# Four engines, one planned order: a decoder layer with its instruction orders exchanged

## The chip, the cores and the metric
The kernel runs on the 8 cores of one Trainium2 chip. Each core computes two of the 16 sequences, with no traffic between cores. The metric is device time in microseconds (us) of the slowest core; a time is the median of several runs.

## The reference
One decoder layer for x of 16 x 112 x 256 and a context of 16 x 375 x 256, all float32. Three sublayers, each followed by a layer norm of x plus the sublayer's output:

```
x = _layernorm(x + attn(x))         # linear attention: elu features of q and k (16 heads, 64 features),
                                    # kv = sum k_f v, attn = q_f kv / (q_f sum k_f); layer norm;
                                    # gelu(x w1) w2; layer norm
x = _layernorm(x + xattn(x, ctx))   # differential cross attention: 16 heads, two softmaxes of 375 keys each,
                                    # a1 - lam * a2, normed per head, Wp
x = _layernorm(x + ffn(x))          # rms norm, causal attention with rope (16 query, 4 key heads), rms norm,
                                    # 8 experts of 512, the 2 best of each token weighted
```

## The kernel before
A core holds its two sequences, A and B, each as a tile of 112 rows. The program of a sequence has these stages, and a step's name is the sequence, a dot and the step:

- linear: xT, k, q, v, kf, qf, kv, at, atT, wo, x1T, h0 to h3, w2_0 to w2_3, x2T, xq. TensorE's part of linear attention and its feed-forward part. On VectorE sum, stats, mean, dev and x are the norms; root1 to root3 on GpSimd are their inverse roots. rows0 and rows1 copy the norms' weights to all rows.
- keys: ctxT, xk, xv, the context's keys and values. SyncE's queue copies keys to a stacked tile (KS) by DMA.
- cross attention in two halves c = 0 and 1 of 16 maps each: stackc (products with a selection matrix, L1185 on QHL and sel), firstc.h (scores with queries in rows, L1405, for the maximum alone), mxc.h on VectorE (L973, the maximum of one first), hi and max (L980, L983), turnc.p (L1419, transposes 8 maxima), turnedc.p on ScalarE (L738, puts them into the stacked queries), scoresc.k (L1436, scores with keys in rows, maximum taken off), expc.k on ScalarE (L749), valuesc.g (L1449, probabilities by values), pvc_sb. turned0 needs hi and max of 8 maxima; scoresc.0 needs turnedc.0, scoresc.6 needs turnedc.1. A first waits for the maximum of the first but one before it (two PSUM banks).
- tail: out0, out1 (L1464), then rec, out_sb, diff, square, ms, subw, adw on VectorE, adT (L1468), wp (L1475), sum4, stats4, mean4, dev4, h1n, with rs_ms and rstd4 on GpSimd.
- causal: h1T (L1210), cqkv (L1486), cosine, kp, qp, kpT, qpT, cs0 to cs3 (L1507), cm and cx on VectorE (L1071 adds the mask, L1075 takes the maxima), cp on ScalarE (L782, exponentials of one cs), cpT (L1517) and cpT_sb (L788), cpv (L1528), cpvT, rca, ca, caT, cwo, x4, h2n, h2T, lg (the router's products).
- experts: 16 units m0 to m15. m0 to m4 work for A alone, m5 to m10 for both sequences, m11 to m15 for B alone. Each is up (L1185), th on ScalarE, hg and gu on VectorE, down (L1568) and acc on VectorE.

What sets the order: each engine's program is cut into steps by generators that `yield` a step's name. `together` (below) walks one list, ORDER, and lets the generator whose next step has that name emit its instructions. So the four lists TENSOR_ORDER, VECTOR_ORDER, SCALAR_ORDER and GPSIMD_ORDER are the program order of the engines. Each engine runs its instructions in this order and waits on semaphores where the data is not there; a step that waits holds all that stands behind it on its engine. SyncE's queue has its own fixed order. `idle` emits, for each entry of IDLE, that many transposes of the identity into an unused bank (L1194): they compute nothing.

```
def together(order, *ways):
    nxt = {}
    for way in map(iter, ways):
        nxt[next(way, None)] = way
    for stage in order:
        if stage in nxt:
            way = nxt.pop(stage)
            nxt[next(way, None)] = way
```

Of the kernel before, what the change touches and what calls it, by code (L numbers as in the profile page):

```python
# [140 lines left out]
A.scores0.0 A.scores0.1 A.first0.13 B.w2_2 A.scores0.2 A.first0.14 A.first0.15 B.w2_3 A.scores0.3 A.scores0.4 A.first1.0
A.first1.1 A.scores0.5 A.turn0.1 A.first1.2 A.values0.0 A.first1.3 A.scores0.6 A.first1.4 A.first1.5 A.scores0.7 A.scores0.8
A.values0.1 A.first1.6 A.scores0.9 A.scores0.10 A.first1.7 A.first1.8 A.scores0.11 A.values0.2 A.turn1.0 A.first1.9 A.first1.10
A.values0.3 A.first1.11 B.x2T A.first1.12 A.scores1.0 A.scores1.1 A.first1.13 B.xq0 A.scores1.2 A.first1.14 A.first1.15
A.scores1.3 B.xq1 A.scores1.4 A.scores1.5 A.out0 A.turn1.1 B.stack0 A.values1.0 A.scores1.6 A.scores1.7 B.first0.0 B.first0.1
A.scores1.8 A.values1.1 B.first0.2 B.first0.3 B.stack1 A.scores1.9 B.first0.4 B.first0.5 A.scores1.10 A.scores1.11 A.values1.2
B.first0.6 B.first0.7 A.adT0 A.values1.3 B.first0.8 A.wp0 B.first0.9 B.turn0.0 A.out1 B.first0.10 B.first0.11 B.scores0.0
B.scores0.1 idle1.0 B.scores0.2 B.scores0.3 B.first0.12 B.first0.13 B.first0.14 B.first0.15 A.adT1 B.scores0.4 B.scores0.5
B.first1.0 A.wp1 B.turn0.1 B.first1.1 B.values0.0 B.first1.2 B.scores0.6 B.scores0.7 B.first1.3 B.first1.4 B.scores0.8 B.values0.1
A.h1T B.first1.5 B.scores0.9 B.first1.6 A.cqkv0 A.cqkv1 B.first1.7 B.scores0.10 B.first1.8 B.scores0.11 B.values0.2 B.turn1.0  # L150
B.values0.3 A.kpT A.qpT B.first1.9 B.first1.10 B.scores1.0 B.scores1.1 A.cs0 B.scores1.2 B.scores1.3 A.cs1 A.cs2 B.first1.11
B.out0 A.cs3 A.cpT0 A.cpT1 B.scores1.4 B.first1.12 B.first1.13 A.cpT2 B.first1.14 B.first1.15 B.scores1.5 A.cpT3 B.turn1.1 A.cpv0
A.cpv1 B.values1.0 B.scores1.6 A.cpvT B.scores1.7 B.scores1.8 B.values1.1 A.caT B.scores1.9 B.scores1.10 B.scores1.11 A.cwo B.adT0
B.values1.2 B.values1.3 B.wp0 A.h2T B.out1 m0.up0 m0.up1 m0.up2 m0.up3 m1.up0 B.adT1 m1.up1 B.wp1 A.lg m1.up2 m1.up3 m0.down0
B.h1T m0.down1 B.cqkv0 B.cqkv1 m2.up0 m2.up1 m2.up2 B.kpT B.qpT m2.up3 B.cs0 B.cs1 m1.down0 B.cs2 m1.down1 B.cs3 B.cpT0 m3.up0
B.cpT1 m3.up1 m3.up2 B.cpT2 B.cpT3 m3.up3 B.cpv0 B.cpv1 m2.down0 m2.down1 B.cpvT m4.up0 B.caT m4.up1 B.cwo m4.up2 m4.up3 m3.down0
B.h2T m3.down1 B.lg m5.up0 m5.up1 m4.down0 m4.down1 m6.up2 m6.up3 m5.down0 m5.down1 m7.up0 m7.up1 m6.down0 m6.down1 m8.up2 m8.up3
# [1514 lines left out]
```

## Time and profile before
| | |
|---|---|
| median of 3 runs | 226.63 us (226.63 to 227.85) |
| the profiled execution | 226.82 us |
| span of its slowest core (core 5) | 225.1 us |
| spans of the 8 cores | 222.6 to 225.1 us |
| busy on core 5: TensorE products | 212.4 us (94%) |
| TensorE weight loads | 173.6 us (77%) |
| VectorE | 126.3 us (56%) |
| ScalarE | 97.8 us (43%) |
| GpSimd | 38.5 us (17%) |

PE is TensorE's products, PEld its weight loads, DVE VectorE, ACT ScalarE, POOL GpSimd, SP SyncE. A group of instructions has its source line, tiles (written <- read), shapes and count. Ends of products are modelled, so neighbours overlap in the rows and starts are the better marks. A float32 product leaves two records, a single-pass one (first, scores, stack) leaves one.

### The profile page before, as it was taken

Reading aid. Unit: us, or ns where it says so; the run is one execution under the profiler, and the core shown is the slowest. Engines: PE = TensorE matmul, PEld = TensorE weight load, DVE = VectorE, ACT = ScalarE, POOL = GpSimd, SP = SyncE. Lnnn points to the kernel's source line nnn. Section 1 sums busy time; section 2 is a strip of 40 time slices with the busy share of each in tenths; the row PEclk is TensorE's granted clock in tenths of the full one; section 3 lists DMA queues with packets and bytes.
Section 4 is the critical chain, followed back from the end, with each engine's and each line's share of the span. In section 5 each row is a group of like instructions: output and inputs, shape, how many; then the busy total and the mean of one; then the engine's idle time right before and its main releaser. Section 6 shows DMA issues by size and latency. Waiting matters only on the chain.

```text
span 225.1 us, 4117 instructions; the slowest of 8 cores (222.6 to 225.1 us)
## 1 busy us (share of the span) xinstructions
PE 212.4 (94%) x1605; PEld 173.6 (77%) x1605; DVE 126.3 (56%) x322; ACT 97.8 (43%) x228; POOL 38.5 (17%) x72
## 2 busy tenths in 40 slices
...
GB/s 130 262 316 294 175 91 3 1 0 22 131 209 266 293 133 17 262 3 1 3 1 0 281 1 86 197 194 100 268 1 0 26 256 135 147 210 69 3 0 41
DMA packets 9887, 26.05 MB, mean 116 GB/s; under 512 B 1870, under 2 KB 5906, under 8 KB 8332
## 3 DMA queue, kind: packets, MB, share of 16 engines
...
## 4 chain that ended last, share of the span: by engine, by line
PE 68%; issue 12%; DVE 10%; ACT 7%; POOL 1%; POOLq 0%
PE psum L1185 33%; PE psum L1568 8%; PE psum L1436 5%; PE psum L1405 4%; PE psum L1358 3%; PE psum L1449 3%; ACT QS L738 3%; PE psum L1210 2%; DVE MX L973 2%; PE psum L1507 2%; PE psum L1194 2%; DVE sel L832 1%; PE psum L1486 1%; DVE SM L1075 1%; PE psum L1419 1%
## 5 line engine op out<-in xcount | busy, mean ns | idle before, releaser
L973 DVE TENSOR_REDUCE MX<-psum 112x1 f32<-112x375 f32 x64 | 33.2, 543 | 9.6 <-PE psum L1405 9.4
L760 ACT ACTIVATE TH<-psum 128x448 f32<-128x448 f32 x16 | 8.7, 543 | 55.6 <-PE psum L1185 55.6
L1157 DVE SCALAR_TENSOR_TENSOR HG<-TH,psum 128x448 f32<-128x448 f32 x16 | 9.9, 620 | 35.0 <-ACT TH L760 35.0
L1185 PE MATMUL psum<-H2T,FF_RAW 128*128 128x112 f32 (+1 forms) x192 | 28.0, 302 | 0.0
L1185 PEld LDWEIGHTS psum<-H2T,FF_RAW 128*128 128x128 f32 x192 | 26.9, 191 | 0.6 <-ACT H2T L803 0.3
L749 ACT ACTIVATE STAGE<-psum 125x448 f32<-125x448 f32 x48 | 23.7, 540 | 4.1 <-PE psum L1436 3.4
L1405 PE MATMUL psum<-KS,QS 128*112 128x376 f32 x64 | 22.9, 400 | 0.8 <-DVE MX L973 0.5
L1436 PE MATMUL psum<-QS,KS 128*125 128x448 f32 x48 | 17.6, 416 | 1.4 <-ACT QS L738 0.9
L1185 PE MATMUL psum<-H2T,LATE_RAW 128*128 128x112 f32 x128 | 15.5, 275 | 0.0
L1405 PEld LDWEIGHTS psum<-KS,QS 128*112 128x112 f32 x64 | 10.7, 176 | 6.0 <-DVE MX L973 3.4
L1185 PEld LDWEIGHTS psum<-H2T,LATE_RAW 128*128 128x128 f32 x128 | 15.2, 192 | 0.2
L569 POOL TENSOR_TENSOR SMX<-SMX,MHALF 112x8 f32<-112x8 f32 (+1 forms) x6 | 8.0, 1330 | 39.3 <-DVE SMX L1015 31.2
L1185 PE MATMUL psum<-H2T,IN_RAW 128*128 128x112 f32 (+1 forms) x96 | 14.0, 300 | 0.0
L1185 PEld LDWEIGHTS psum<-H2T,IN_RAW 128*128 128x128 f32 x96 | 13.6, 191 | 0.5
L1436 PEld LDWEIGHTS psum<-QS,KS 128*125 128x125 f32 x48 | 8.3, 186 | 5.5 <-ACT STAGE L749 2.7
L738 ACT ACTIVATE QS<-psum,HEADS 32x224 fp32r<-32x224 f32 x32 | 11.4, 427 | 2.1 <-PE psum L1419 1.9
L1449 PE MATMUL psum<-STAGE,XV 125*32 125x112 f32 x384 | 12.3, 263 | 0.0
L1449 PEld LDWEIGHTS psum<-STAGE,XV 125*32 125x32 f32 x384 | 8.8, 109 | 3.6 <-issue 2.1
L633 POOL TENSOR_TENSOR RSTD<-VE,MHALF 112x1 f32<-112x1 f32 x2 | 1.2, 596 | 60.1 <-DVE VE L1173 60.1
L782 ACT ACTIVATE big<-big,SM 112x112 f32<-112x112 f32 x32 | 9.7, 377 | 2.9 <-DVE SM L1075 2.7
L729 ACT ACTIVATE QS<-psum,HEADS 128x448 fp32r<-128x448 f32 x16 | 9.4, 631 | 3.0 <-PE psum L1185 3.0
L677 ACT ACTIVATE TT<-psum 128x224 f32<-128x224 f32 x10 | 3.5, 355 | 16.2 <-PE psum L1210 16.2
...
## 6 DMA issues: line engine op xcount, KB each, us to landing
...
```

The source lines that it names most:

```text
L729: act.activation(QS[n % 2][:, :, j, :], PS[:, 2 * u + 1, 0:G * S].rearrange("p (g q) -> p g q", g=G), ACT.Copy, scale=HEADS[:, j:j + 1]).t ...
L738: ins = act.activation(QS[n % 2][maxrows, 2 * p:2 * p + 2, j, :], TB[q][maxrows, 0:2 * S].rearrange("p (g q) -> p g q", g=2), ACT.Copy, sc ...
L749: act.activation(PT[g % 2][:, kc, :], score_bank(u, c, k)[0:KT, 0:G * S], ACT.Exp).then_inc(pt_sb, 1)
L760: act.activation(TH[q % 2][:], PM[:, 2 * (q % 2), 0:EC * S], ACT.Tanh, scale=0.5).then_inc(tanh_sb, 1)
L782: ins = act.activation(v, v, ACT.Exp, bias=small(u, 112 + NKV * t + r))
L973: dve.tensor_reduce(MX[:, G * g + j:G * g + j + 1], MB[u][c][h % 2][0:S, 0:SK], AX, ALU.max, negate=True).then_inc(mx, 1)
L1157: dve.scalar_tensor_tensor(HG[q % 2][:], TH[q % 2][:], 1.0, gate, ALU.add, ALU.mult).then_inc(hg_sb, 1)
L1185: ins = pe.matmul(o, l, r, start=(t == 0), stop=(t == len(parts) - 1))
L1405: pe.matmul(MB[u][c][h % 2][0:S, 0:SE], QS[n % 2][:, g, j, :], KS[u][:, g % 2, 2 * c + g // 2, :], start=True, stop=True).then_inc(s_ps, 1)
L1436: pe.matmul(score_bank(u, c, k)[0:KT, 0:G * S], KS[u][:, g % 2, 2 * c + g // 2, kc * KT:(kc + 1) * KT], QS[n % 2][:, g].rearrange("p j q - ...
L1449: ins = pe.matmul(PM[rows_of[j], 3, g * S:(g + 1) * S], XV[u][:, kc, at:at + Q], PT[g % 2][:, kc, j * S:(j + 1) * S], start=(kc == 0), sto ...
L1568: ins = pe.matmul(PS[0:S, bank_of(q, unit.seqs[u]), 0:D], g[:, f, u, :], w2[:, chunk, :], start=(chunk == 0), stop=(chunk == EC - 1))
```

## The change
Only the four lists and IDLE differ. No instruction is added; the two transposes of idle1.0 are gone. Of TensorE's 341 steps 265 stand at another place in the list, of VectorE's 281 steps 173, of ScalarE's 159 steps 87, of GpSimd's 30 steps 2 (A.x2_bias and B.x_beta change places).

```diff
 TENSOR_ORDER = """
-A.xT A.k rows0 A.q A.v A.kf0 rows1 A.ctxT0 A.ctxT1 A.qf0 A.kv0 A.kv1 A.xk0 A.xk1 B.xT A.at0 A.at1 B.k B.q A.atT B.v A.wo B.kf0
...
+A.xT A.k A.q A.v rows0 A.kf0 rows1 A.ctxT0 A.ctxT1 B.xT A.qf0 A.kv0 A.kv1 A.xk0 A.xk1 A.at0 A.at1 B.k B.q A.atT B.v A.wo B.kf0
...
 SCALAR_ORDER = """
...
-B.exp0.8 B.exp0.9 A.cqkv_sb B.exp0.10 B.exp0.11 B.turned1.0 B.pv0_sb A.qpT_sb B.exp1.0 B.exp1.1 B.exp1.2 B.exp1.3 A.cp0 A.cp1
...
+B.exp0.9 A.qpT_sb B.exp0.10 B.exp0.11 B.turned1.0 A.cp0 B.pv0_sb B.exp1.0 A.cp1 B.exp1.1 B.exp1.2 A.cpT0_sb A.cp2 A.cpT1_sb A.cp3
...
-IDLE = {"idle1.0": 2}
+IDLE = {}
```

TensorE between A.wp1 (L1475) and A.cqkv (L1486), with A.h1T (L1210), before:

```order
L1475 MATMUL psum<-WpT,TTX 112x256
L1419 MATMUL psum<-ident,MHL 32x112 x2
L1405 MATMUL psum<-KS,QS 112x376
L1449 MATMUL psum<-STAGE,XV 32x112 x12
L1405 MATMUL psum<-KS,QS 112x376
L1436 MATMUL psum<-QS,KS 125x448 x2
L1405 MATMUL psum<-KS,QS 112x376 x2
L1436 MATMUL psum<-QS,KS 125x448
L1449 MATMUL psum<-STAGE,XV 32x112 x12
L1210 MATMUL psum<-ident,XN 128x112 x2
L1405 MATMUL psum<-KS,QS 112x376
L1436 MATMUL psum<-QS,KS 125x448
```

The same place of the change:

```order
L1475 MATMUL psum<-WpT,TTX 112x256
L1436 MATMUL psum<-QS,KS 125x448 x2
L1405 MATMUL psum<-KS,QS 112x376
L1419 MATMUL psum<-ident,MHL 32x112 x2
L1405 MATMUL psum<-KS,QS 112x376
L1449 MATMUL psum<-STAGE,XV 32x112 x12
L1210 MATMUL psum<-ident,XN 128x112 x2
L1405 MATMUL psum<-KS,QS 112x376
L1436 MATMUL psum<-QS,KS 125x448
L1405 MATMUL psum<-KS,QS 112x376
L1486 MATMUL psum<-f_wqkvT,TT 112x384 x2
```

A.h1T has seven products' steps fewer between it and A.wp1: B.first1.2 to 1.4, B.scores0.6 to 0.8 and B.values0.1 now follow it, while B.scores0.4, 0.5 and B.first1.0 stand behind A.wp1 instead of ahead of it.

VectorE in A's causal attention, masks (L1071) and maxima of the scores (L1075), before:

```order
L973 TENSOR_REDUCE MX<-psum 112x1
L1064 COPY KPT<-psum 32x112 x4
L973 TENSOR_REDUCE MX<-psum 112x1 x2
L1071 SCALAR_TENSOR_TENSOR big<-psum,MASK 112x448
L1075 TENSOR_REDUCE SM<-big 112x4
L1071 SCALAR_TENSOR_TENSOR big<-psum,MASK 112x448
L1075 TENSOR_REDUCE SM<-big 112x4
L1071 SCALAR_TENSOR_TENSOR big<-psum,MASK 112x448
L1075 TENSOR_REDUCE SM<-big 112x4
L1071 SCALAR_TENSOR_TENSOR big<-psum,MASK 112x448
L1075 TENSOR_REDUCE SM<-big 112x4
L973 TENSOR_REDUCE MX<-psum 112x1 x5
```

The same place of the change:

```order
L1071 SCALAR_TENSOR_TENSOR big<-psum,MASK 112x448
L1075 TENSOR_REDUCE SM<-big 112x4
L973 TENSOR_REDUCE MX<-psum 112x1 x2
L1071 SCALAR_TENSOR_TENSOR big<-psum,MASK 112x448
L1075 TENSOR_REDUCE SM<-big 112x4
L1071 SCALAR_TENSOR_TENSOR big<-psum,MASK 112x448
L1075 TENSOR_REDUCE SM<-big 112x4
L1071 SCALAR_TENSOR_TENSOR big<-psum,MASK 112x448
L973 TENSOR_REDUCE MX<-psum 112x1 x2
L1075 TENSOR_REDUCE SM<-big 112x4
L973 TENSOR_REDUCE MX<-psum 112x1 x4
L1001 RECIPROCAL SMX<-psum 112x16
```

Four of B's maxima (L973) stand between the first and the last of A's reductions.

ScalarE in A's causal attention, the exponentials cp (L782) and the copies cpT_sb (L788) with B's exponentials (L749), before:

```order
L776 ACTIVATE big<-psum 128x448
L749 ACTIVATE STAGE<-psum 125x448 x4
L782 ACTIVATE big<-big,SM 112x112 x8
L788 ACTIVATE big<-psum 112x448
L782 ACTIVATE big<-big,SM 112x112 x4
L788 ACTIVATE big<-psum 112x448
L782 ACTIVATE big<-big,SM 112x112 x4
L749 ACTIVATE STAGE<-psum 125x448
L788 ACTIVATE big<-psum 112x448 x2
L738 ACTIVATE QS<-psum,HEADS 32x2x112 x4
```

The same place of the change, from A.cp0 on:

```order
L782 ACTIVATE big<-big,SM 112x112 x4
L752 ACTIVATE PV<-psum 128x448
L749 ACTIVATE STAGE<-psum 125x448
L782 ACTIVATE big<-big,SM 112x112 x4
L749 ACTIVATE STAGE<-psum 125x448 x2
L788 ACTIVATE big<-psum 112x448
L782 ACTIVATE big<-big,SM 112x112 x4
L788 ACTIVATE big<-psum 112x448
L782 ACTIVATE big<-big,SM 112x112 x4
L749 ACTIVATE STAGE<-psum 125x448 x2
L788 ACTIVATE big<-psum 112x448 x2
L738 ACTIVATE QS<-psum,HEADS 32x2x112 x4
```

One of B's exponentials stood between the first cp and the last copy; now there are five, and B.pv0_sb (L752).

## Rows read from the trace of the kernel before

**Rows 1.** The page: the span, and TensorE's busy time, share and instructions.

```profile
span 225.1 us, 4117 instructions; the slowest of 8 cores (222.6 to 225.1 us)
...
PE 212.4 (94%) x1605; PEld 173.6 (77%) x1605; DVE 126.3 (56%) x322; ACT 97.8 (43%) x228; POOL 38.5 (17%) x72
```

**Rows 2.** Cores: span and mean granted clock of core 2.

```profile
core 2: 222.8 us, clock 0.996
```

**Rows 3.** Stretches: window, length, busy us of each engine (count), clock, DMA.

```profile
44.00:52.00 8.00, 7.82 (x38) 6.58 (x39) 3.46 (x11) 2.04 (x5) 2.09 (x4) 0.79 0.00 0
52.00:90.00 38.00, 37.57 (x371) 28.98 (x370) 28.60 (x71) 29.24 (x68) 4.59 (x7) 1.00 0.52 159
90.00:126.60 36.60, 32.80 (x325) 20.62 (x323) 28.47 (x74) 29.61 (x77) 6.73 (x8) 1.00 0.17 60
126.60:217.70 91.10, 91.07 (x603) 82.41 (x602) 42.56 (x108) 18.82 (x48) 5.63 (x8) 1.00 0.32 115
```

**Rows 4.** Waits of TensorE from 90 to 127 us: total, times, longest.

```profile
PE psum L1436 <- ACT QS L738: 0.9, 2, 0.6
PE psum L1210 <- DVE XN L1094: 0.7, 1, 0.7
```

**Rows 5.** The chain that ended last: start, length, work.

```profile
101.29 0.42 PE psum L1210 x2
...
108.12 1.02 PE psum L1507 x2
109.17 0.64 DVE big L1071
...
113.39 0.62 DVE SM L1075
...
117.43 0.93 PE psum L1528 x8
...
125.81 0.41 PE psum L1210 x2
```

**Rows 6.** Timeline of TensorE, firsts among h and w2 products: start, length.

```profile
54.58 0.40 PE L1405 MATMUL psum<-KS,QS 128*112 128x376 f32 x1
54.82 1.04 PE L1185 MATMUL psum<-TT,FF_RAW 128*128 128x112 f32 x8
...
66.52 0.50 PE L1405 MATMUL psum<-KS,QS 128*112 128x376 f32 x2
66.86 1.02 PE L1358 MATMUL psum<-FF_RAW,HT 128*112 128x256 f32 x4
```

**Rows 7.** Timeline of TensorE around B.stack1, B.turn0.0 and A.out1.

```profile
85.48 1.00 PE L1185 MATMUL psum<-QHL,sel 128*128 128x112 f32 x8
86.31 0.42 PE L1436 MATMUL psum<-QS,KS 128*125 128x448 f32 x1
...
90.46 0.36 PE L1419 MATMUL psum<-ident,MHL 112*32 112x112 f32 x2
90.65 0.60 PE L1464 MATMUL psum<-ident,PV 128*112 128x128 f32 x4
91.01 0.68 PE L1405 MATMUL psum<-KS,QS 128*112 128x376 f32 x2
```

**Rows 8.** Timeline of VectorE: A.sum4 and A.h1n.

```profile
97.44 0.41 DVE L1026 TENSOR_TENSOR X<-psum,X 112x256 f32<-112x256 f32 x1
...
99.98 0.35 DVE L1041 TENSOR_SCALAR XN<-XN,SMX 112x256 f32<-112x256 f32 x1
```

**Rows 9.** Timeline of VectorE: five maxima in a row.

```profile
113.92 2.68 DVE L973 TENSOR_REDUCE MX<-psum 112x1 f32<-112x375 f32 x5
```

**Rows 10.** Timeline of ScalarE: two cp, an exponential, a turn.

```profile
110.48 2.41 ACT L782 ACTIVATE big<-big,SM 112x112 f32<-112x112 f32 x8
...
115.95 0.53 ACT L749 ACTIVATE STAGE<-psum 125x448 f32<-125x448 f32 x1
...
117.47 1.43 ACT L738 ACTIVATE QS<-psum,HEADS 32x224 fp32r<-32x224 f32 x4
```

More of the change, by code:

```diff
@@ L141 @@
[L141 to L157, printed above, removed]
@@ new lines @@
+A.values1.2 A.adT0 A.values1.3 B.first0.8 B.first0.9 A.wp0 A.out1 B.turn0.0 B.stack1 B.first0.10 B.scores0.0 B.scores0.1
+B.first0.11 B.first0.12 B.first0.13 B.first0.14 A.adT1 B.scores0.2 B.first0.15 B.scores0.3 A.wp1 B.scores0.4 B.scores0.5
+B.first1.0 B.turn0.1 B.first1.1 B.values0.0 A.h1T B.first1.2 B.scores0.6 B.first1.3 A.cqkv0 A.cqkv1 B.first1.4 B.first1.5
+B.scores0.7 B.scores0.8 B.values0.1 B.scores0.9 B.first1.6 B.first1.7 A.kpT B.scores0.10 A.qpT B.scores0.11 B.values0.2 A.cs0
+B.turn1.0 B.values0.3 B.first1.8 B.first1.9 A.cs1 B.scores1.0 B.scores1.1 A.cs2 A.cs3 B.scores1.2 B.first1.10 B.first1.11 A.cpT0
@@ new lines @@
+A.cpT1 B.first1.12 B.first1.13 B.first1.14 B.first1.15 B.scores1.3 B.scores1.4 B.out0 A.cpT2 A.cpT3 B.turn1.1 B.scores1.5 A.cpv0
+A.cpv1 B.values1.0 B.scores1.6 A.cpvT B.scores1.7 B.scores1.8 B.values1.1 A.caT B.adT0 B.scores1.9 B.scores1.10 B.scores1.11 A.cwo
+B.values1.2 B.wp0 B.values1.3 A.h2T B.out1 m0.up0 m0.up1 m0.up2 m0.up3 m1.up0 B.adT1 m1.up1 B.wp1 m1.up2 m1.up3 A.lg m0.down0
+B.h1T m0.down1 B.cqkv0 B.cqkv1 m2.up0 m2.up1 m2.up2 B.kpT B.qpT m2.up3 B.cs0 B.cs1 B.cs2 m1.down0 B.cs3 B.cpT0 m1.down1 B.cpT1
```

78 lines of the change are left out of this document (43 added, 35 removed).

## The prediction

> **What bounds the kernel now.** I read the page first. The slowest core spans 225.1 us and its execution took 226.82 us, so 1.7 us lie around the span; the median of the runs is 226.63, and the sum below is made against 226.82. TensorE shows a product in flight for 212.4 us [rows 1]. Next the table by stretches [rows 3]: from 126.6 to 217.7 us TensorE is busy 91.07 of 91.10 us, so no order can shorten that stretch, only begin it sooner. From 52 to 90 it is busy 37.57 of 38 us. From 90 to 126.6 it is busy 32.80 of 36.60: 3.8 us of true idle time, while VectorE works 28.5 us and ScalarE 29.6 us of the 36.6, neither full. The waits there [rows 4] name ScalarE's and VectorE's results one after another, which is what a latency chain looks like, and the chain of waits [rows 5] shows which one: A's causal attention. A.h1T begins at 101.29 us, A.cs0 at 108.12, VectorE masks and reduces from 109.17 to 114.01 without a break, the products with V (A.cpv) begin at 117.43, A.h2T at 125.81, and the full stretch follows. **The question is therefore when A.h2T starts**; everything before it is the same set of products in both orders, less two idle transposes.
>
> The clock takes its share too: from 44 to 52 us the mean granted clock is 0.79 [rows 3], a piece at 1.2 GHz among 2.4 GHz. Core 2, which has no such fall in mid-kernel and a mean clock of 0.996, spans 222.8 us [rows 2], the slowest 225.1 [rows 1]: the fall costs about 2.3 us on a core that has it. Ahead of it TensorE turned sparse, and around it (A.w2_0 to B.wo) both orders have the same products in the same sequence. I leave it where it is: 0.
>
> **Switches between kinds: about 0.** Sort TensorE's steps into single-pass products (first, scores, stack), the small tiled ones (values, cpv) and the rest: the old list changes between these 92 times, and so does the new one. A switch has a price: one lone first among h products takes from 54.58 to 54.82, 0.24 us, two in a row from 66.52 to 66.86, 0.17 us each [rows 6], so at most 0.07 us. Even ten switches that no count shows would be 0.7 us; I take 0. Between finer kinds (first against scores) a few changes go, and nothing in these rows prices them above zero.
>
> **From the start to 52 us: 0.** rows0 moves behind A.q and A.v, B.xT and init move ahead, lam0 and lam2 move ahead of A.den, so A.xk_hi waits behind lam1 for about 1 us. The first products still follow each other on TensorE, and the keys' copies to the stacked tile, which A.xk_hi releases, are wanted only at the first "first", 30 us later. Without that cover the delay would cost 1 us. The bounds are +1 and -0.2 (the 0.18 us idle in 44 to 52 [rows 3]).
>
> **From 52 to 90 us: -0.4.** The new order issues A.first in pairs with two or more other steps between pairs, so each pair finds its maxima done (0.54 us each, from the five in a row [rows 9]). The idle time there is only 0.43 us [rows 3]; I take all of it. The other bound is +1, as much as a stretch with the same partners and a worse order could wait.
>
> **From A.out1 to A.h2T, leg by leg.** Old times are from out1's end at 91.01.
> 1. *Ahead of A.out1: -1.0.* B.stack1 and B.turn0.0 move behind it. stack1 takes 85.48 to 86.31, the turn 90.46 to 90.65 [rows 7].
> 2. *out1 to A.h1T: 10.3 us become 9.2, -1.1.* Moved behind h1T: three firsts (0.17 each), three scores (0.2 to 0.25 each) and values0.1 (0.7), and the two idle transposes (0.2) vanish, 2.1 us together; stack1 and the turn come in with 1.0. That leaves -1.1. A wait takes the place of another here. VectorE needs from 97.44 to 100.3 us for A.sum4 to A.h1n [rows 8], and after A.wp1 TensorE now has only some 2 us of products ahead of A.h1T, where it had over 4: it stands for about 1 us, and B.first1.2 and B.scores0.6 stand behind. The waits for the turned maxima (0.9 us [rows 4]) shrink by as much, since stack1 now lies behind B.turn0.0 and values0.0 and h1T behind B.turn0.1.
> 3. *h1T to cs0: 6.8 us become 6.6, -0.2.* kpT and qpT are asked for four to six steps sooner, and ScalarE is no longer in a turn when qpT ends.
> 4. *cs0 to the end of cx3: 5.9 us become 7.8, +1.9.* VectorE's order now puts B.mx1.8, mx1.9, mx1.10 and mx1.11 between cx0 and cx3, where nothing stood before: 4 x 0.54 [rows 9] = 2.2, less 0.3 that cs0 to cm0 took longer before (1.05 us).
> 5. *cx3 to cpv0: 3.4 us become 4.7, +1.3.* On ScalarE pv0_sb and exp1.0 stand ahead of cp1, then exp1.1 and exp1.2 ahead of cpT0_sb and cp2, and exp1.3 and exp1.4 ahead of the last two copies, where one exponential stood after cp3. Each is 0.53, each cp 1.2 us (eight in 2.41) [rows 10]. cp3 can start 1.5 us after cx3 rather than 0.8 (+0.7), and one more exponential follows it (+0.5 with the queue).
> 6. *cpv0 to A.h2T: 8.4 us become 8.3, -0.1.* The same steps; only B.adT0 and B.wp0 trade places with others.
>
> Sum: -1.0 -1.1 -0.2 +1.9 +1.3 -0.1 = +0.8, with -0.4 from 52 to 90: **226.8 + 0.4 = 227.2 us**. The sum's bounds: if the four maxima and the exponentials all fall into idle time, legs 4 and 5 are 0 and the time is 224.0; if leg 2's gain does not come and leg 5 doubles, it is 229.6.
>
> Behind A.h2T, B.lg moves from ahead of m5.up0 to inside m6.down, and VectorE does B's choice of experts between m6.gu and m8.hg. m7.down0 comes some 3.9 us after B.lg and needs m7.gu, which is done after about 3 us, so no wait. A.out moves far ahead of B.out_mv; it ran beside GpSimd's root before: 0.
>
> Here the Trainium skill reads the profile otherwise. Perfetto Trace Analysis, section Identifying the Most-Contended Engine, says that busy time of products overrates how full TensorE is and that weight-load busy time is the better measure. Weight loads fill 20.62 of 36.6 us from 90 to 126.6, against 82.41 of 91.1 later [rows 3]; at the later density the former would need 22.8 us, a headroom of 13.8 us where busy time shows 3.8, and 28.98 us of loads from 52 to 90 would leave 6 us more. By the rule a new order could reach some 210 us; by the idle time no less than 222.4.
>
> **Rivals.**
> - *The inserted work is free* (24%): VectorE idles 8 us and ScalarE 7 us of the 36.6, and if the maxima and exponentials land there, the earlier start of A's chain is kept: 224.0, at the far end 222.4 with all of the 3.8, 0.43 and 0.18 us of idle time gone. Against it: they stand in the queue ahead of the chain's own steps, and a queue does not skip.
> - *TensorE's idle time is not its headroom* (2 of those 24): the products themselves run closer together, and 221 or less comes out; the full stretch's 0.905 of load density is the only row for it. The skill's rule on weight loads is this case.
> - *ScalarE's queue locks with TensorE's* (16%), slower: exp1.2 stands ahead of A.cpT0_sb and waits for B.scores1.2, which stands behind A.cs3, which waits for VectorE's cm1. It decides once cs3 ends later than exp1.1. By my legs cs0 starts 15.8 us after out1, and the four cs (0.8 each), turn1.0, values0.3, two firsts and two scores (1.7 together) end at 20.7; on ScalarE turned1.0 (1.43), two cp (1.2 each), pv0_sb and two exponentials (0.53 each) run from 17.1 to 22.4 [rows 10]. So 1.7 us of late maxima are enough. Every further us goes into A.h2T at full price; leg 5 then costs twice (+1.3) and leg 2's wait for h1n (1 us) is not repaid: 229.5.
> - *The clock falls a second time* (4%), because the two idle transposes are gone and TensorE waits at 92 to 95 us. That costs what the first fall does, 2.3 us: 229.5. Against it: stack1 now fills that place.
> - *The change does nothing*: the same switches, and waits only moved. That is inside my forecast.
>
> **Numbers.** My forecast (within 1%, about what a measurement of this kernel can tell from no change, 2.3 us) has 56%, its own range 225 to 228.6. Range for 8 in 10: 223.9 to 229.5, from the free case to the locked one. Faster by over 1%: 24%; within 1%: 56%; slower: 20%.
>
> **What would show it.** In the new profile: A.out1's end about 1.4 us sooner; A.h1T waiting some 1 us for VectorE's XN; the four masks and reductions spread over 7 us, not 5; A.cpv near 118; A.h2T near 126.2; from there to the end the same 91 us. I am wrong if idle time from 90 to A.h2T falls under 2.5 us (free case) or passes 5.5 us (locked), or if the piece at 1.2 GHz is missing on all cores or comes twice.

## The result and the profile after

The changed kernel takes 228.73 us in the median, the kernel before 227.0 in the same session: a ratio of **1.0062, 95% interval 1.0033 to 1.0091**, which is 1.4 us slower. Some executions run slow on a whole die whatever the kernel (one of the change's eight, 249.36 us): they count in the medians given here and in no ratio. The forecast was 227.2 us, within 1%. The page and the cores of the changed kernel's profiled execution (229.23 us):

```profile
span 227.4 us, 4113 instructions; the slowest of 8 cores (223.2 to 227.4 us)
...
PE 212.7 (94%) x1603; PEld 174.5 (77%) x1603; DVE 125.1 (55%) x322; ACT 97.7 (43%) x228; POOL 38.7 (17%) x72
```

```profile
core 1: 223.7 us, clock 0.996
...
core 5: 225.2 us, clock 0.990
...
core 7: 227.4 us, clock 0.981
```

Core 7 ends last. Most cores also fall to half clock behind their last product, where TensorE has nothing left to do; that fall is left out of what follows. Core 5 has the half-clock piece of [rows 3] too, at 46.4 us, and was the slowest core of [rows 1]; core 1 has none before its last product. On core 5, with stretches cut at the same places as far as A.h2T, which moved from 125.81 [rows 5] to 125.47 (length, then busy us and count of PE, PEld, DVE, ACT, POOL, the clock, DMA share and GB/s):

```profile
44.00:52.00 8.00, 7.89 (x38) 6.70 (x39) 3.28 (x10) 3.14 (x7) 2.21 (x4) 0.79 0.00 0
...
52.00:90.00 38.00, 36.93 (x369) 29.11 (x368) 29.24 (x73) 28.30 (x66) 4.64 (x7) 1.00 0.53 162
90.00:125.50 35.50, 31.89 (x321) 20.32 (x318) 27.16 (x72) 28.95 (x75) 6.83 (x8) 1.00 0.14 50
```

TensorE stands idle for 3.6 us from 90 us to A.h2T where it stood for 3.8 [rows 3], and for 1.07 us from 52 to 90 where it stood for 0.43. The middle was moved about, not emptied. Its marks on TensorE of core 5 (start, length, engine, line, tiles, shapes, and in brackets the idle time before with what ended it):

```profile
89.63 0.60 PE L1464 MATMUL psum<-ident,PV 128*112 128x128 f32 x4
...
91.94 0.47 PE L1436 MATMUL psum<-QS,KS 128*125 128x448 f32 x1 [0.45 <-ACT QS L738]
...
98.80 0.49 PE L1210 MATMUL psum<-ident,XN 112*128 112x112 f32 x2 [0.71 <-DVE XN L1041]
...
105.33 1.01 PE L1507 MATMUL psum<-KPT,big 128*112 128x448 f32 x2
...
117.19 0.96 PE L1528 MATMUL psum<-big,CV 112*32 112x448 f32 x8
...
125.47 0.41 PE L1210 MATMUL psum<-ident,XN 112*128 112x112 f32 x2 [0.61 <-DVE XN L1094]
```

A.out1 comes 1.0 us sooner than in [rows 7], A.h1T 2.5 sooner than in [rows 5] and waits 0.71 us for VectorE, A.cs0 2.8 sooner; then the causal block gives most of it back. The loss is elsewhere. TensorE's first products on core 7:

```profile
6.07 2.47 PE L1185 MATMUL psum<-TT,IN_RAW 128*128 128x112 f32 x16
10.49 1.98 PE L1185 MATMUL psum<-IN_RAW,TT 128*112 128x256 f32 x4 [1.95 <-DMA IN_RAW<-in_w_qkvT]
12.27 2.57 PE L1185 MATMUL psum<-ACC,ident 112*112 112x460 f32 x4
14.77 1.12 PE L1185 MATMUL psum<-PD_RAW,HT 64*112 64x256 f32 x8
```

A.k and A.q run in one piece, and A.v (x4 at 10.49) finds its weights not landed. rows0 (ACC, ident), which filled this wait in the old order, stands behind A.v. There, on core 5 of the kernel before, rows0, A.q, A.v and A.kf0 follow each other without a wait:

```profile
7.80 1.81 PE L1185 MATMUL psum<-ACC,ident 112*112 112x460 f32 x4
9.45 1.04 PE L1185 MATMUL psum<-TT,IN_RAW 128*128 128x112 f32 x8
10.33 1.03 PE L1185 MATMUL psum<-IN_RAW,TT 128*112 128x256 f32 x4
11.29 1.12 PE L1185 MATMUL psum<-PD_RAW,HT 64*112 64x256 f32 x8
```

In the change A.q waits for its own weights too, on four of the eight cores. On core 5:

```profile
7.83 1.15 PE L1185 MATMUL psum<-TT,IN_RAW 128*128 128x112 f32 x8 [1.01 <-DMA IN_RAW<-in_w_qkvT]
9.63 1.12 PE L1185 MATMUL psum<-IN_RAW,TT 128*112 128x256 f32 x4 [0.65 <-DMA IN_RAW<-in_w_qkvT]
```

Both waits together are 1.05 to 2.01 us over the cores, and at most 0.18 us in the kernel before. On core 7 the clock also falls here, from 10.6 us on, right behind the wait:

```profile
8.00:20.00 12.00, 10.00 (x47) 6.05 (x48) 2.77 (x5) 4.41 (x10) 7.40 (x12) 0.86 0.99 302
```

A.v's four products take 1.98 us here and 1.12 on core 5, rows0's four 2.57 and 1.71. A.kf0 starts at 14.77, on the other seven cores at 11.5 to 12.5, and in the kernel before at 10.3 to 11.3. Core 7 falls a second time at 48.1 us. That makes it 2.2 us longer than core 5, whose span is the old one within 0.1. In four of the seven executions behind the ratio the slowest core has a mean clock of 0.981 or less, as core 7 has.

### The profile page after: what moved, and what is told of

It is laid out like the page before. It is cut to its first block, busy times and chain, and to the rows that moved or that the text cites. A ratio compares the mean times of both kernels' runs of the same rounds, so it can differ in the third digit from the quotient of the medians.

```text
span 227.4 us, 4113 instructions; the slowest of 8 cores (223.2 to 227.4 us)
## 1 busy us (share of the span) xinstructions
PE 212.7 (94%) x1603; PEld 174.5 (77%) x1603; DVE 125.1 (55%) x322; ACT 97.7 (43%) x228; POOL 38.7 (17%) x72
## 4 chain that ended last, share of the span: by engine, by line
PE 64%; issue 12%; DVE 11%; ACT 5%; DMA 3%; POOL 2%; SPq 2%; POOLq 0%; DVEq 0%; ACTq 0%
PE psum L1185 33%; PE psum L1568 8%; PE psum L1405 4%; PE psum L1436 3%; PE psum L1358 3%; PE psum L1449 3%; DMA IN_RAW<-in_w_qkvT 3%; DVE MX L973 2%; PE psum L1210 2%; PE psum L1507 1%; PE psum L1486 1%; POOL SMX L569 1%; PE psum L1234 1%; SPq L465 1%; PE psum L1528 1%
## 5 line engine op out<-in xcount | busy, mean ns | idle before, releaser
L973 DVE TENSOR_REDUCE MX<-psum 112x1 f32<-112x375 f32 x64 | 32.9, 541 | 8.3 <-PE psum L1405 7.7
L749 ACT ACTIVATE STAGE<-psum 125x448 f32<-125x448 f32 x48 | 23.7, 540 | 2.0 <-PE psum L1436 1.5
L1405 PE MATMUL psum<-KS,QS 128*112 128x376 f32 x64 | 21.9, 390 | 1.5 <-DVE MX L973 1.3
L1405 PEld LDWEIGHTS psum<-KS,QS 128*112 128x112 f32 x64 | 10.8, 175 | 7.1 <-DVE MX L973 4.5
L1449 PE MATMUL psum<-STAGE,XV 125*32 125x112 f32 x384 | 12.5, 263 | 0.0
L782 ACT ACTIVATE big<-big,SM 112x112 f32<-112x112 f32 x32 | 9.7, 378 | 1.5 <-DVE SM L1075 1.5
```

Of the source, the lines that this page charges most:

```text
L749: act.activation(PT[g % 2][:, kc, :], score_bank(u, c, k)[0:KT, 0:G * S], ACT.Exp).then_inc(pt_sb, 1)
L782: ins = act.activation(v, v, ACT.Exp, bias=small(u, 112 + NKV * t + r))
L973: dve.tensor_reduce(MX[:, G * g + j:G * g + j + 1], MB[u][c][h % 2][0:S, 0:SK], AX, ALU.max, negate=True).then_inc(mx, 1)
L1405: pe.matmul(MB[u][c][h % 2][0:S, 0:SE], QS[n % 2][:, g, j, :], KS[u][:, g % 2, 2 * c + g // 2, :], start=True, stop=True).then_inc(s_ps, 1)
L1449: ins = pe.matmul(PM[rows_of[j], 3, g * S:(g + 1) * S], XV[u][:, kc, at:at + Q], PT[g % 2][:, kc, j * S:(j + 1) * S], start=(kc == 0), sto ...
```

## The experiments

Spans and starts swing by a microsecond with the landing of the weights, and the clock falls on some cores and not on others. So two readings are kept apart below: the ratio, and **legs** between marks of TensorE, medians over the eight cores of each profile, worked out from the starts in the traces. The names are those of the steps (line numbers are one higher in the experiments' kernels); an edit is to the TensorE list where nothing else is said. In us:

| leg | before | change | experiment 1 | experiment 8 |
|---|---|---|---|---|
| A.k to A.kf0 | 4.76 | 6.23 | 4.83 | 5.00 |
| A.kf0 to A.h0 | 20.34 | 19.45 | 19.45 | 19.45 |
| B.ctxT0 to A.out1 | 46.40 | 44.17 | 45.44 | 44.15 |
| A.out1 to A.h1T | 10.57 | 9.17 | 9.17 | 9.16 |
| A.h1T to A.cs0 | 6.90 | 6.53 | 6.53 | 6.53 |
| A.cs0 to the end of A.cx3 | 5.88 | 8.01 | 8.00 | 8.00 |
| A.cx3 to A.cpv0 | 3.39 | 3.84 | 3.84 | 3.84 |
| A.cpv0 to A.h2T | 8.42 | 8.28 | 8.28 | 8.27 |
| A.h2T to the last product | 94.08 | 94.65 | 94.65 | 94.07 |

The third leg is 1.1 to 1.4 us longer on a core whose clock falls in it, and 2.6 us longer where the fall lasts twice as long (experiment 7, core 4); its median hides how many did.

**1. rows0 ahead again.** The changed kernel, rows0 where it was:

```diff
-A.xT A.k A.q A.v rows0 A.kf0
+A.xT A.k rows0 A.q A.v A.kf0
```

> The change with one step moved back on TensorE alone: rows0 ahead of A.q and A.v again. Theory A (the start): A.v asks for its weights at 8.7 us, before they have landed, stands up to 1.9 us, and on some core this starts a second piece at 1.2 GHz; with rows0 back, A.v starts at about 10 us on all cores without a wait, no core has two such pieces, and the slowest core is about 1.5 us faster than in the change: 227.2 us, ratio to before 1.001 (0.998 to 1.004). Theory B (the middle or the tail holds the loss, the start only shifts it): the time stays at 228.4 or more, ratio 1.006.

Measured: 0.9972 (0.9951 to 0.9993), 226.59 us. One step's place is worth 2.0 us (1.0062 less 0.9972): 1.4 in the leg to A.kf0, the rest perhaps the early falls, of which this profile has none. But this profile shows what the change's own did not. On core 0 the clock falls at 43.5 us and again at 94.7:

```profile
90.00:94.50 4.50, 3.65 (x20) 2.33 (x18) 4.06 (x13) 4.17 (x10) 1.64 (x1) 1.00 0.76 291
94.50:98.20 3.70, 3.66 (x12) 2.48 (x11) 2.83 (x11) 1.98 (x5) 0.12 (x1) 0.54 0.00 0
```

TensorE was busy for 3.65 of the 4.5 us before. Out1 to h1T takes 9.96 us on this core against 9.17, so this fall costs 0.8.

**2. The mirror.** The kernel before, rows0 moved behind A.v:

```diff
-A.xT A.k rows0 A.q A.v A.kf0
+A.xT A.k A.q A.v rows0 A.kf0
```

> The kernel before with one step moved on TensorE alone: rows0 behind A.v, as the change has it. Theory A: A.v waits for its weights from about 8.7 us on, some core gets a second piece at 1.2 GHz in many executions, ratio to before 1.004 to 1.010. Theory B: the wait is absorbed by the slack ahead of A.at0, ratio 1.000 to 1.002. In addition rows0_sb stands ahead of A.k_sb on ScalarE in this kernel, so A.kf0 comes late by up to 1.5 us more; if that shows in A.kf0's start, it is to be taken off the difference.

Measured: 1.0128 (1.0103 to 1.0153), 230.13 us. The leg to A.kf0 is 7.28 us, 2.5 longer; all later legs are those of the kernel before. This is not a pure mirror of experiment 1. ScalarE's list was left as it was, with its copy of rows0's result (L654) ahead of the copy of A.k (L684), which A.kf0 reads. ScalarE, then TensorE's A.kf0, on core 1:

```profile
11.74 1.00 ACT L654 ACTIVATE ROW<-psum 112x460 f32<-112x460 f32 x2 [3.62 <-PE psum L1186]
12.63 0.36 ACT L684 ACTIVATE HT<-psum 128x224 f32<-128x224 f32 x1
```

```profile
13.13 1.12 PE L1186 MATMUL psum<-PD_RAW,HT 64*112 64x256 f32 x8 [1.43 <-ACT HT L684]
```

A.kf0 waits 1.43 us for it on every core, and on none in the change, whose ScalarE list has A.k_sb first. That leaves about 1.1 of the 2.5 us for the waits for weights, the size that the change shows.

**3. Old orders behind A.h2T as well.** Experiment 1, and from A.h2T on the old lists of TensorE, VectorE and ScalarE:

```diff
-m2.up3 B.cs0 B.cs1 B.cs2 m1.down0 B.cs3 B.cpT0 m1.down1 B.cpT1
+m2.up3 B.cs0 B.cs1 m1.down0 B.cs2 m1.down1 B.cs3 B.cpT0 m3.up0 B.cpT1
...
```

> The change with rows0 ahead of A.q and, from A.h2T on, the old orders of TensorE, VectorE and ScalarE. On every core the stretch from A.h2T to the last product is 0.57 us longer in the change (94.65 against 94.09). Theory A: that is the new tail's own (waits for QP and for the masks of B, and lg's place), and it goes: 0.5 to 0.6 us below e1, so 226.5 to 226.7, ratio to before 0.999. Theory C: it comes from the state in which the middle leaves the engines, then this equals e1.

Measured: 0.9967 (0.9947 to 0.9986), 226.05 us. The last leg is 94.08 again, so the new tail is what costs 0.57 us, on every core alike. Which of its steps cost it is not taken apart: on core 4 of the change B's transposes of QP wait 0.14 us and a product on GU 0.12, and the kernel before has neither. The time barely shows it: on core 3 of this profile the clock falls at 45.1 and at 92.9 us, and in 6 of its 12 timed runs the slowest core has a mean clock of 0.981 or less, as one with two falls has.

**4. The weights sooner.** The changed kernel, SyncE's issue of A.v's weights ahead of B's x:

```diff
-            sp.dma_start(X[1][:], io["x"][1, :, :]).then_inc(x_loaded[1], 16)
             sp.dma_start(W["w_qkvT"][:, :, 2 * D:3 * D], w_qkv[:, :, 2 * D:3 * D]).then_inc(v_loaded, 16)
+            sp.dma_start(X[1][:], io["x"][1, :, :]).then_inc(x_loaded[1], 16)
```

> The change with two DMA issues exchanged on SyncE's queue: A.v's weights ahead of B's x. Theory A: the weights land some 0.5 us sooner (one issue takes 0.5 us), A.v's wait shrinks by as much, from 0.9 to 1.9 us to 0.4 to 1.4, and second pieces at 1.2 GHz become rarer: 227.5 to 228.2 us, ratio 1.002 to 1.005. Theory B: no effect, 1.006.

Measured: 1.0031 (1.0009 to 1.0054), 227.98 us. The leg to A.kf0 goes from 6.23 to 5.79 us. The weights land between 8.5 and 10.5 us, in the median of the cores at 9.2, where the change has 8.9 to 10.5 and 9.6. So a third of the loss can be had here; rows0 back in its place gives all of it.

**5. The wait filled with empty work.** The changed kernel, with ten idle transposes ahead of A.v's wait:

```diff
                 yield f"{AB[u]}.v"
+                if not u:
+                    for _ in range(10):
+                        pe.transpose(PM[:, 0, 0:P], ident[:], ident[:])
                 pe.wait_ge(v_loaded, 16)
```

> The changed kernel with ten transposes of the identity on TensorE ahead of A.v's wait for its weights, so that the engine has work while it waits. Nothing else differs. Theory A (the wait for the weights and the clock that falls on it are two costs, and the fall is the larger one where it happens): no core shows a half-clock piece at 10 to 12 us any more, the cores keep one at 44 to 49 us or none, A.kf0 still starts at 11.5 to 13 us since the weights land no earlier, and the time is 227.5 to 228.3 where the changed kernel has 228.7. Theory B (the wait is all of it, the early fall was one core's chance): a half-clock piece comes at 10 to 12 us on some core as before, and the time stays at 228.3 to 229.

Measured: 1.0032 (1.0000 to 1.0064), 228.13 us. The leg to A.kf0 is 6.34 us, as without them, and no core falls at 10 to 12 us, where one of eight did in the change. One falls at 19.3 us instead (core 5), and two at 95 and 96. Both theories kept the wait, and the leg shows it; A.q's wait is not filled and is 0.7 to 1.3 us on four cores. Whether the early fall costs as well, theory A's point, this run does not show: the intervals of this run and of the change overlap (the difference is 0.7 us), and one core in eight is too few to tell its absence from chance.

**6. The idle transposes, taken out of the kernel before.**

```diff
-B.scores0.1 idle1.0 B.scores0.2
+B.scores0.1 B.scores0.2
...
-IDLE = {"idle1.0": 2}
+IDLE = {}
```

> The kernel before without its two idle transposes (idle1.0, behind B.scores0.1 on TensorE). Theory A (they kept TensorE's clock up at 92 to 95 us, and the second half-clock piece that the changed kernel with rows0 first shows at 92.9 and 94.7 us on some cores comes of their being dropped): on one to three of the eight cores of the profile a half-clock piece begins at 91 to 95 us besides the one at 44, and more of the timed cores than the 7 of 232 of the kernel before have a mean clock under 0.984; the time is 227.2 to 228.2 against 226.9. Theory B (the new order makes the second fall, not the missing transposes): no piece past 50 us, mean clocks as before, time 226.6 to 227.1.

Measured: 1.0015 (0.9985 to 1.0046), 227.27 us; no core of the profile falls past 50 us, and 2 of 80 timed cores have a mean clock under 0.984 (5 of 216 in the kernel before). The clock speaks for theory B: in the old order the two transposes show no use. The time lies where theory A had it, 0.2 us above theory B's, but the interval takes in no change at all.

**7. The idle transposes, put into the new order.** Experiment 3, with

```diff
-B.scores0.0 B.scores0.1 B.first0.11
+B.scores0.0 B.scores0.1 idle1.0 B.first0.11
...
-IDLE = {}
+IDLE = {"idle1.0": 2}
```

> The changed kernel with rows0 ahead of A.q and with the old orders of TensorE, VectorE and ScalarE from A.h2T on (226.05 when it ran so), and now with the two idle transposes back, behind B.scores0.1. Theory A (the second fall comes of the missing transposes): no half-clock piece past 50 us on any core, at most 2 of 96 timed cores with a mean clock under 0.984 (8 of 96 without them), and the slowest core one with a single fall: 225.4 to 225.9. Theory B (the transposes are work on TensorE's path and the fall is the order's): the piece at 92 to 95 us stays on one core in eight, out1 to A.h1T 9.3 instead of 9.17 us, time 226.1 to 226.4.

Measured: 0.9953 (0.9925 to 0.9982), 225.87 us. Out1 to h1T is 9.16 us, so the transposes cost nothing there. 1 of 96 timed cores is under 0.984; in experiments 1 and 3, without them, 16 of 192. The profiles agree. Of the 40 cores with the new middle and no transposes (the change, experiments 1, 3, 4 and 5) four fall between 92 and 97 us, and of the 40 with them (experiments 7, 8, 10, 11 and 12) none; in the old order none falls there, with or without. With experiment 6 this points to the new order *and* the missing transposes together. The counts are small, and the time does not separate the two kernels (0.9953 and 0.9967).

**8. The fall at 44 us.** Experiment 7, with five more idle transposes ahead of B.ctxT0, which waits 0.58 us for VectorE:

```diff
-A.xv2 B.at0 B.at1 B.ctxT0
+A.xv2 B.at0 B.at1 idle0.0 B.ctxT0
...
-IDLE = {"idle1.0": 2}
+IDLE = {"idle0.0": 5, "idle1.0": 2}
```

> The kernel of the third of these runs with five more idle transposes ahead of B.ctxT0 on TensorE, where it waits 0.58 us for VectorE at 42.4 us before the clock falls at 43 to 45 us. Theory A (the fall at 44 us needs that wait): most cores show no half-clock piece at all, spans are 222.6 to 222.9 as those of cores without a fall have been, and the time is 224.3 to 224.9. Theory B (the fall at 44 us is of the thin products of at1, ctxT and xT behind it, or of the chip's load, and a half microsecond more of work does not hold it): five or six of eight cores fall at 43 to 49 us as before, time 225.5 to 226.2. If the transposes push B.ctxT0 back, its start moves from 42.9 to 43.2 us and the time grows by up to 0.3.

Measured: **0.9890 (0.9850 to 0.9929), 224.53 us, the fastest kernel of the study.** The place on core 0 of experiment 3, whose clock falls at 45.3 us, and then on core 1 of this one, TensorE's timeline:

```profile
43.03 0.59 PE L1235 MATMUL psum<-ident,CTX_RAW 125*128 125x125 f32 x3 [0.58 <-DVE XV L884]
```

```profile
42.30 0.74 PE L1195 MATMUL psum<-ident 128*128 128x128 f32 x5
```

The stretch from 44 to 52 us there (core 0) and here (core 1):

```profile
44.00:52.00 8.00, 8.00 (x39) 6.54 (x38) 3.27 (x9) 3.97 (x8) 2.22 (x5) 0.79 0.00 0
```

```profile
44.00:52.00 8.00, 8.00 (x47) 6.34 (x47) 4.09 (x11) 4.25 (x10) 2.27 (x5) 1.00 0.00 0
```

Both are busy for all 8.00 us, one with 39 products at a mean clock of 0.79, the other with 47 at 1.00. No core of this profile falls ahead of its last product, and of 48 timed cores one is under 0.9925, against 113 of 216 of the kernel before in the same session:

```profile
core 1: 222.3 us, clock 1.000
...
core 5: 222.1 us, clock 1.000
```

In all profiles together the clock falls between 43 and 50 us on 43 of the 72 cores without the five transposes and on none of the 40 with them (experiments 8 to 12). The B.ctxT0 they precede starts no later (43.03 in the median of the cores, 42.98 in experiment 3).

**9. The kernel before, its clock held.** The same five transposes at the same place of the old order.

```diff
-A.xv2 B.at0 B.at1 B.ctxT0
+A.xv2 B.at0 B.at1 idle0.0 B.ctxT0
...
-IDLE = {"idle1.0": 2}
+IDLE = {"idle0.0": 5, "idle1.0": 2}
```

> The kernel before with five idle transposes more, ahead of B.ctxT0 on TensorE, where it waits 0.58 us for VectorE at 43.4 us. Theory A (the wait lets the clock fall at 44 us whatever the order, and the old order is otherwise what its two undisturbed cores showed): no core shows a half-clock piece, every span is 222.6 to 223.1 us, and the time is 224.7 to 225.2, a ratio of 0.990 to 0.992. Theory B (the transposes hold the clock only in the new order, whose products behind B.ctxT0 stand closer): half-clock pieces stay on three or more of eight cores and the time stays at 226.5 to 227.

Measured: 0.9936 (0.9912 to 0.9961), from four executions of 225.3 to 225.8 us. No core of the profile falls. Theory A, with a miss of 0.5 us in the size.

**10. The change, its clock held.** Both groups of transposes in the changed kernel, all else as the change has it.

```diff
-A.xv2 B.at0 B.at1 B.ctxT0
+A.xv2 B.at0 B.at1 idle0.0 B.ctxT0
...
-B.scores0.0 B.scores0.1 B.first0.11
+B.scores0.0 B.scores0.1 idle1.0 B.first0.11
```

> The changed kernel as it is, with A.q and A.v ahead of rows0 and its own orders to the end, and with both groups of idle transposes: five ahead of B.ctxT0 and two behind B.scores0.1. Theory A (the change is worth what its undisturbed cores show, 1.4 us lost at the start, 1.8 won up to B's first products, 0.3 won up to A.h2T, 0.6 lost behind it, and the rest of its loss was the clock): no half-clock piece past 40 us; spans 223.2 to 224.0 us; about one core in eight or fewer still falls at 10 to 20 us while A.v waits for its weights; the time is 225.5 to 226.2, 0.6 to 1.2 above the kernel before with the same transposes. Theory B (the new order of the middle is the costly part): the legs from out1 to A.h2T come out longer than in the kernel before with the same transposes, and the time is 226.5 or more.

Measured: 0.9997 (0.9972 to 1.0022), 226.77 us; no core of the profile falls. The time is 0.6 us above theory A's, and both marks of theory B came: 226.5 or more, and A.out1 to A.h2T longer than in experiment 9 (35.82 us, 35.17 there). Its conclusion does not follow, since the leg ahead of A.out1 is 0.9 us shorter: from B.ctxT0 to A.h2T the new order is 0.2 us faster.

Against experiment 9 the ratio is 0.6% up, 1.4 us. This is not yet the orders alone. In 5 of the 11 executions behind the ratio the slowest core still has a mean clock of 0.99, as one with a fall has; where it fell is not on record. They took 227.0 to 228.5 us. The six others took 226.3 to 226.5 us, against 225.3 to 225.8 in experiment 9, where no slowest core is under 0.995. **With no fall of the clock in them, the new orders cost 0.9 us, 0.4%.**

**11. B's four maxima behind A's reductions.** Experiment 8, VectorE's list alone:

```diff
-A.cm0 A.cx0 B.mx1.8 B.mx1.9 A.cm1 A.cx1 A.cm2 A.cx2 A.cm3 B.mx1.10 B.mx1.11 A.cx3
+A.cm0 A.cx0 A.cm1 A.cx1 A.cm2 A.cx2 A.cm3 A.cx3 B.mx1.8 B.mx1.9 B.mx1.10 B.mx1.11
```

> The fastest kernel so far (224.53: the changed one with rows0 first, the old orders from A.h2T on and both groups of idle transposes), with the four reductions B.mx1.8 to B.mx1.11, which the change puts between A.cx0 and A.cx3 on VectorE, moved behind A.cx3. Only VectorE's order differs. Theory A (VectorE's work of this stretch is the path up to B.hi1.1, and A.cpv0 stands behind B.scores1.5, which needs it: where the four stand does not matter): A.cs0 to the end of cx3 8.0 to 6.0 us, cx3 to A.cpv0 3.8 to 5.8, A.h2T where it was within 0.1, time 224.4 to 224.7. Theory B (the four reductions are on A's path at their full 2.1 us, as the fourth leg of the forecast had it): A.h2T 1.5 to 2 us sooner, time 222.6 to 223.2. Theory C (B's side is late instead): TensorE waits for B's maxima and the time grows to 225 to 225.5.

Measured: 1.0044 (1.0029 to 1.0058), 228.05 us, 3.5 us slower than experiment 8. Cs0 to cx3 takes 7.22 instead of 8.00 us, and cx3 to A.cpv0 6.79 instead of 3.84. Theory C's direction, and worse than it said. From A.out1 to A.h2T it is 2.1 us (37.91 and 35.80); the rest goes with falls of the clock, for in 8 of the 9 executions behind the ratio the slowest core has a mean clock of 0.98. On core 2, TensorE first in this kernel, then in experiment 8:

```profile
108.09 0.62 PE L1437 MATMUL psum<-QS,KS 128*125 128x448 f32 x1
110.80 0.89 PE L1406 MATMUL psum<-KS,QS 128*112 128x376 f32 x2 [2.08 <-DVE MX L974]
111.52 0.64 PE L1518 MATMUL psum<-ident,big 112*112 112x112 f32 x5
```

```profile
108.30 0.65 PE L1437 MATMUL psum<-QS,KS 128*125 128x448 f32 x1
108.78 0.50 PE L1406 MATMUL psum<-KS,QS 128*112 128x376 f32 x2
109.13 0.55 PE L1518 MATMUL psum<-ident,big 112*112 112x112 f32 x4
```

B.first1.10 (L1406) needs the bank that B.mx1.8 frees, and A.cpT0 (L1518) stands behind it on TensorE. VectorE does all of A's reductions first, and A's own next step is held by B's: it starts 2.4 us later than with the maxima in between. VectorE meanwhile waits for A.cs1:

```profile
106.64 0.62 DVE L1072 SCALAR_TENSOR_TENSOR big<-psum,MASK 112x448 f32<-112x448 f32 x1 [1.25 <-PE psum L1508]
```

These 1.25 us are what two of the four maxima filled. The wait on TensorE brings a fall of the clock as well on two of the eight cores, at 110.9 and 111.9 us.

**12. A's products ahead too.** Experiment 11, with

```diff
-A.cpT2 A.cpT3 B.turn1.1 B.scores1.5 A.cpv0 A.cpv1 B.values1.0
+A.cpT2 A.cpT3 A.cpv0 A.cpv1 B.turn1.1 B.scores1.5 B.values1.0
```

and A.cpv_sb ahead of B.turned1.1 on ScalarE.

> The kernel with the four reductions behind A.cx3, and besides A.cpv0 and A.cpv1 ahead of B.turn1.1 and B.scores1.5 on TensorE, and A.cpv_sb ahead of B.turned1.1 on ScalarE, so that nothing of B's maxima stands ahead of the causal block's products. Theory A (the order alone bound A's path): cx3 to A.cpv0 3.8 us or less with A.cs0 to cx3 at 6.0, A.h2T 1 to 2 us sooner, and since B's last scores and values then come later, the time falls by only 0.3 to 1.0, to 223.5 to 224.2. Theory B (TensorE is full here, and what goes behind A's products stands ahead of something else that ends the stretch): A.h2T sooner but B.out1 and B.h1T later, time 224.3 to 225.

Measured: 1.0134 (1.0103 to 1.0166), 230.39 us, 5.9 above experiment 8. Cx3 to cpv0 is 6.79 as in experiment 11, and TensorE now waits there for the copy of cpT3 with nothing in front to do; cpv0 to A.h2T grows from 8.19 to 9.63. TensorE on core 2:

```profile
117.51 0.96 PE L1529 MATMUL psum<-big,CV 112*32 112x448 f32 x8 [1.07 <-ACT big L789]
```

Both theories expected A.h2T sooner; counted from A.out1 it is 3.5 us later than in experiment 8. In the profile the clock also falls at 112 us on three of the eight cores. B's turn was not what held A.cpv0.

## Why the prediction was right, and where it was not

The time came out 1.5 us above the forecast and inside its range, partly by luck: errors at both ends and in the middle cancelled. Point by point, with the legs of experiments 9 and 10 where the clock would blur them:

- **Start to 52 us: 0. This step failed.** It named the move of rows0, priced only the wait of A.xk_hi, and said that TensorE's first products still follow each other. They do, into waits for the weights of A.q and A.v: +1.5 us in the leg to A.kf0 (4.76 to 6.23; 5.00 to 5.89 in experiments 9 and 10, as the landing varies). The landing of the weights has no term in the prediction. The old order hid it behind rows0, so hardly any wait stood in the profile before: a step that moves away from between two products has to be priced with the landing time of what the second one reads. And A.kf0 to A.h0 gave back 0.89 us (20.34 to 19.45), which was not seen either. A.at0's wait for VectorE's KVB, 0.51 us in experiment 9, is gone on seven cores of experiment 10; another 0.3 us is a price of switches, below. The two add up to +0.6 us, or to 0.0 by experiments 9 and 10, inside the bounds of +1 and -0.2: that is luck, as neither was in the forecast.
- **Switches between kinds: 0.** Counted by wrong kinds. The list was sorted by passes, and products of 64 rows were counted with those of 128. TensorE's starts of B.kf0, A.xv0 and B.qf0 and of A.x1T behind them, in experiment 9 (old order), then in experiment 10 (new), core 1:

```profile
27.08 1.12 PE L1186 MATMUL psum<-PD_RAW,HT 64*112 64x256 f32 x8
28.13 1.13 PE L1186 MATMUL psum<-KV_RAW,CTXT 128*125 128x256 f32 x4
29.18 1.15 PE L1186 MATMUL psum<-HT,PD_RAW 64*128 64x112 f32 x16
30.27 0.49 PE L1211 MATMUL psum<-ident,X1E 112*128 112x112 f32 x2
```

```profile
27.77 1.12 PE L1186 MATMUL psum<-PD_RAW,HT 64*112 64x256 f32 x8
28.73 1.04 PE L1186 MATMUL psum<-HT,PD_RAW 64*128 64x112 f32 x16
29.70 1.13 PE L1186 MATMUL psum<-KV_RAW,CTXT 128*125 128x256 f32 x4
30.67 0.41 PE L1211 MATMUL psum<-ident,X1E 112*128 112x112 f32 x2
```

  The same three steps take 3.19 us where they alternate (64, 128, 64 rows) and 2.90 where the two of 64 stand together: 0.1 us a step. That the switch is the cause is a reading of these rows; no run varies it alone.
- **52 to 90 us and ahead of out1: -0.4 and -1.0.** Together -0.9 (45.07 to 44.18, clock held). The move of stack1 and the turn paid as forecast, the -0.4 did not come: idle time there rose from 0.43 to 1.07 us.
- **Out1 to h1T: -1.1.** -1.4, and A.h1T's wait for XN was there with 0.71 us against 1 foretold. Right.
- **h1T to cs0: -0.2.** -0.4. Right.
- **cs0 to cx3: +1.9.** +2.1, the size right, the reason only in part. With the four maxima gone from between (experiment 11) 1.3 of the 2.1 us stay. VectorE's wait of 1.25 us for A.cs1 has that size: TensorE now has B.turn1.0, B.values0.3 and two firsts between A.cs0 and A.cs1, where it had two scores. The maxima cost 0.8, since two of them fill this wait.
- **cx3 to cpv0: +1.3.** +0.45. This term was mis-sized. ScalarE starts cp3 0.8 us after cx3's end (114.17 less 113.34), no later than the forecast had it in the old order, and not 1.5: cp2 is well under way when cx3 ends.

```profile
112.73 0.61 DVE L1075 TENSOR_REDUCE SM<-big 112x4 f32<-112x448 f32 x1
```

```profile
112.63 1.22 ACT L782 ACTIVATE big<-big,SM 112x112 f32<-112x112 f32 x4
...
114.17 1.22 ACT L782 ACTIVATE big<-big,SM 112x112 f32<-112x112 f32 x4
115.29 0.96 ACT L749 ACTIVATE STAGE<-psum 125x448 f32<-125x448 f32 x2
```

  (VectorE's last reduction, then ScalarE's cp2, cp3 and two of B's exponentials, the changed kernel, core 5.)
- **cpv0 to h2T: -0.1.** -0.14. Right.
- **Behind h2T: 0.** +0.57 on every core, gone with the old lists (experiment 3). Only B.lg's move was looked at; the steps of B's causal attention among the experts' products, which moved too, were called the same 91 us with no row read for them. This term failed as well.

From B.ctxT0 to A.h2T the forecast said +0.4 us and the orders give -0.2. With the start (+1.5 -0.9) and the tail (+0.6) that makes +0.9 by the legs, or +0.3 with the start of experiment 10's own profile (+0.9 -0.9). Executions without a fall of the clock differ by 0.9 us, and the slowest cores of the two profiles by 1.0 (223.6 and 224.6). So the orders account for about 0.9 of the 1.4 us that the change lost; the other 0.5 is the clock's part, by difference, and no run splits it further. The outcome was right because a missed loss at both ends met a missed gain in the middle.

The forecast named its own test: wrong if the piece at 1.2 GHz comes twice. On core 7 it did. Of the rivals:

- *The clock falls a second time* (4%): this happened. On core 7 of the change the first of two falls came behind the wait for weights, not at 92 to 95 us; at that place the clock fell in experiments 1, 3 and 5, where the transposes are missing too. Its price was too high. The 2.3 us were read off two cores' spans, [rows 1] and [rows 2], which also differ in when their weights landed. By the third leg the fall at 44 us costs 1.1 to 1.4 us, the one at 94.7 us 0.8.
- *The inserted work is free* (24%): true of half of it, and it did not decide.
- *ScalarE's queue locks* (16%): not seen; A.cx3 to A.cpv0 grew by 0.45 us, not by twice 1.3.
- *TensorE's idle time is not its headroom*: no order here came near. The best kernel takes 224.53 us with its clock held, 2.1 above the 222.4 that the prediction drew from idle time; from A.out1 to A.h2T its weight loads (the second pair) are as sparse as in [rows 3]:

```profile
87.00:123.03 36.03, 32.31 (x326) 21.01 (x324) 27.81 (x73) 29.00 (x76) 6.83 (x8) 1.00 0.19 54
```

  The Trainium skill's rule (Perfetto Trace Analysis, section Identifying the Most-Contended Engine) would leave it 13 us there (21.01 over the density of 0.905 is 23.2). This is an estimate from the weight loads alone; the section asks for the products' share of peak rate beside them, which the prediction did not work out, and its own 13.8 and 6 us less make 207 us, not 210. No kernel here showed any of this headroom, which speaks against the rule as a forecast of this case and does not refute it.

## What to carry to other kernels

Before pricing a moved step, ask what it covered: a step between two products may be there for a transfer, and a profile in which a wait is covered shows no wait. In a queue that two chains share, work of the other chain that frees a buffer belongs between the steps of the first, and moving it behind can hold both (experiment 11, A.h2T 2.1 us later and the time 3.5 us longer). And where one core in two shows a fall of the clock behind a wait of half a microsecond, a few empty products in that wait are worth trying before any new order: five transposes brought the old kernel 0.6%, and with the new middle, the old ends and two more transposes 1.1%.

## What the chip showed beyond expectation

- TensorE's clock fell to half 0.7 to 3 us behind waits of only 0.45 to 0.6 us, after stretches in which it was still busy for four fifths of the time (3.65 of 4.5 us, experiment 1). The same waits passed without a fall on other cores. On 108 of the 216 timed cores of the kernel before the mean clock was that of one fall; with five transposes of 0.74 us together it was so on 1 of 80 (experiments 8 and 9), and on 7 of 88 in experiment 10, where A.v waits as well. All pieces in the profiled executions stood at 1.2 or 2.4 GHz, nothing between, as the Trainium skill has it for the clock gate (TensorE: Matmul & The Clock Gate, Part 1).
- The weights of A.v landed anywhere from 8.4 to 10.8 us after the start, over the cores of all profiles, and from 8.5 to 10.5 us when asked for one place sooner in the queue.
- Steps of 64-row and 128-row products took about 0.1 us longer each where they alternated. This is read from one place, and no run varies it alone.
